# Scalar-engine tiles written out, silu's table loaded ahead, and a later wait for the ternary weights, in a macaron block on one core

## The chip, the cores and the metric

One core of a Trainium2 chip runs the whole program in one launch. Times are device microseconds of that core, from launch to end. The engines are TensorE (PE; its weight loads are listed as PEld), VectorE (DVE), ScalarE (ACT), GpSimd (POOL) and SyncE (SP, which here only issues transfers). Each runs its own instruction stream in order and waits for the others on semaphores.

## The reference

Six residual steps over x of 2 x 512 tokens with 256 features, all in float32:

```python
x = x + 0.5 * L0_ffn(layernorm(x))     # stage 0: silu(gate) * up, width 704, int weights (w - 128) * scale
x = x + L0_attn(layernorm(x))          # stage 1: random-feature attention
x = x + 0.5 * L0_ffn(layernorm(x))     # stage 2
x = x + 0.5 * L1_ffn(layernorm(x))     # stage 3: width 1024, ternary weights, rms norm of h
x = x + L1_attn(layernorm(x))          # stage 4: state-space mixing, 64 heads
x = x + 0.5 * L1_ffn(layernorm(x))     # stage 5
```

The feed-forward step of the first layer takes `silu(gate * s_gate) * (up * s_up)`, where gate and up are products with integer weights less 128; its down product is scaled by `s_down`. The ternary weights of the second layer are made on the chip: for every group of 64 weights in bfloat16 the mean of their absolute values is a scale, each weight is rounded to -1, 0 or 1 times that scale, and the result goes through `w + (w_hat - w)`.

## The kernel before

X lies in on-chip memory for the whole program. A feed-forward stage goes over the hidden width in tiles of 128: six tiles in stages 0 and 2, eight in stages 3 and 5. The weights of a tile are copied by POOL into one of two slots of `ring` (line 364). Each engine has its own loop of two tiles per turn (`Fori`), and a tile goes like this:

- PE, `gate_up` (line 433): for each half of the tokens (n = 0, 1) eight matmuls of 512 columns into the banks 4+2n (gate) and 5+2n (up). It waits for `ring_gu` and, for each half, until DVE has taken the tile before out of the same banks (`h_ready`).
- ACT: silu of the gate bank (line 489), with the scale `sGU` of the tile in the first layer; then, in the first layer, the copy of a slice of ternary weights to bfloat16 (line 592, `ternary_copy`); then the high part HH of each half of h, rounded for PE (line 497); in the first layer two copies that widen the ternary scales (lines 597 and 598), in the second the squares for the rms norm (line 501).
- DVE: h = up * silu(gate) (line 535); in the first layer the slice's group sums (line 606, which waits for `q_copy`), its negation (line 607) and its scales (611, 613); the low part HL of h (line 542); in the first layer four steps that choose the ternary values (lines 625 to 631).
- PE, `down` (line 454): 16 matmuls of 256 columns with HH and HL into the banks 0 to 3. PE does gate/up of tile c+1 ahead of down of tile c.
- POOL: copies for the next tile (line 364), each after PE has used the slot, and between them two additions that round the slice (lines 636 and 639), or in the second layer the sums of the squares (line 376).

Ahead of the tiles stand layer norm (DVE lines 301 to 311, POOL 318), 16 transposes (PE 326) and the split of x into XH (ACT, line 333) and XL (DVE, line 341). Behind them, in the first layer, DVE scales the four result banks and adds them to X (lines 556 and 559), after the last `down`. Between the stages all engines meet in a barrier.

The ternary slices are six in stage 0 and six in stage 2. Their raw weights arrive in `QW` by DMA: the first part is issued by SP at the start of the kernel, behind x, W0, sGU and sD (lines 1810 to 1817). ACT waits for them (`w1_loaded`) ahead of its first tile. Stage 3 begins with turning the ternary weights (PE 652 and 655, ACT 661). Semaphores that count through a loop are compared with a register in a loop and with a constant outside one.

The table loads of ACT are not in the source; they are placed ahead of an activation whose function may not be in the tables at hand. The silu of the stages has such a load at line 489. The table at the start of the kernel is loaded at line 333, and stage 1 uses Sqrt and Sin, stage 4 Exp, Ln and Silu, some of them with one-column activations into `warm` that bring a load forward.

Of the kernel before, what the change touches and what calls it, by code (L numbers as in the profile page):

```python
# [19 lines left out]
ACT = mybir.ActivationFunctionType  # L20
# [69 lines left out]
def macaron(nc, a, stages=6):  # L90
    ctx = ExitStack()
    with ctx:
        def sb(name, shape, dt=fp32):
            return ctx.enter_context(nc.sbuf_tensor(name, shape, dt))
# [3 lines left out]
        def sem(name):  # L98
            if name not in sems:
                sems[name] = ctx.enter_context(nc.semaphore(name))  # L100
            return sems[name]
# [13 lines left out]
        ones = sb("ones", [P, P])  # L115
# [3 lines left out]
        sGU = sb("sGU", [P, 2, J0])  # L119
# [6 lines left out]
        warm = sb("warm", [P, 2])  # L126
# [349 lines left out]
        def ffn_scalar(act, stage):  # L476
            c0, J = J_OF[stage]
            layer = 0 if J == J0 else 1
            if stage == 3:
                ternary_scalar(act)  # L480
            for n in range(2):
                ln_split_scalar(act, stage, n)

            def tile(c, j, par):
                t = Ticks(act, c, [0, -2] + ([-2 * J0 - 1] if layer else [-1]))
                for n in range(2):
                    act.wait_ge(sem(f"gu_ready{n}"), t.at(0))
                    act.nop(nofuse=True)
                    act.activation(SG[:, n, :], ps[:, 4 + 2 * n, :], ACT.Silu,
                                   scale=1.0 if layer else sGU[:, 0, ds(j, 1)]).then_inc(sem(f"sg_ready{n}"), 1)  # L490
                if layer == 0:
                    ternary_copy(act, j, par, t)
                for n in range(2):
                    act.wait_ge(sem(f"h_ready{n}"), t.at(0))
                    if n == 0:
                        act.wait_ge(sem("down_done"), t.at(-2))
                    act.activation(HH[:, par, n * HALF:(n + 1) * HALF], H32[:, n, :],
                                   ACT.Copy).then_inc(sem(f"hi_ready{n}"), 1)
                    if layer:
                        act.wait_ge(sem(f"sq_added{n}"), t.at(-2 * J0 - 1))  # L500
                        act.activation(SQ[:, n, :], H32[:, n, :], ACT.Square).then_inc(sem(f"sq_ready{n}"), 1)
                if layer == 0:
                    ternary_wide(act, t)

            if layer == 0:
                act.wait_ge(sem("w1_loaded"), 16 if stage == 0 else 48)
            with act.Fori(0, J // 2) as k:
                for par in range(2):
                    tile(c0 + 2 * k + par, 2 * k + par, par)

        def ffn_vector(dve, stage):
            c0, J = J_OF[stage]
            layer = 0 if J == J0 else 1
# [5 lines left out]
            for n in range(2):  # L519
                ln_split_vector(dve, stage, split, n)  # L520
            if stage == 0:
                dve.wait_ge(sem("w0_loaded"), 48)
                dve.tensor_scalar(W0F[:, 1:J0, :], W0[:, 1:J0, :], -ZERO_POINT, None,
                                  ALU.add).then_inc(sem("w0_made"), 1)
                vs.step(dve.tensor_scalar(sD[:, :], sD[:, :], 0.5, None, ALU.mult))
                vs.wait(dve)
# [62 lines left out]
        def ternary_copy(act, j, par, t):  # L589
            act.wait_ge(sem("q_done"), t.at(-2))  # L590
            act.nop(nofuse=True)
            act.activation(QB[:, par, :], QW[:, ds(j, 1), :].squeeze(1), ACT.Copy).then_inc(sem("q_copy"), 1)
# [510 lines left out]
        class Turn:  # L1103
# [23 lines left out]
            def tile(self, b, n):  # L1127

                return self.value(2, n - b * UNITS)
# [675 lines left out]
        @block.sync  # L1805
        def _(sp):
            rows = a["x"].rearrange("(t p) d -> p t d", p=P)
            for n in range(2):
                half = slice(n * TILES // 2, (n + 1) * TILES // 2)
                sp.dma_start(X[:, half, :], rows[:, half, :]).then_inc(sem(f"x_loaded{n}"), 16)  # L1810
            sp.dma_start(W0[:, 0, :], a["w0"][:, 0, :]).then_inc(sem("w0_first"), 16)
            sp.dma_start(sGU[:, :, :], a["s_gu"]).then_inc(sem("w0_loaded"), 16)
            sp.dma_start(W0[:, 1:J0, :], a["w0"][:, 1:J0, :]).then_inc(sem("w0_loaded"), 16)
            sp.dma_start(sD[:, :], a["s_down"].unsqueeze(0).broadcast_to([P, DIM])).then_inc(sem("w0_loaded"), 16)

            early = J0 * NS // C1
            sp.dma_start(QW.rearrange("p s e -> p (s e)").rearrange("p (r c) -> p r c", c=C1),
                         a["w_gu"].rearrange("(r p) c -> p r c", p=P)[:, 0:early, :]).then_inc(sem("w1_loaded"), 16)
            barrier(sp, 1)

            sp.dma_start(WQ, a["wqkv"]).then_inc(sem("wa_loaded"), 16)
            sp.dma_start(WOA, a["wo"]).then_inc(sem("wa_loaded"), 16)
            sp.dma_start(BQ, a["bqkv"].unsqueeze(0).broadcast_to([P, QKV])).then_inc(sem("wa_loaded"), 16)
            sp.dma_start(BO, a["bo"].unsqueeze(0).broadcast_to([P, DIM])).then_inc(sem("wa_loaded"), 16)
            sp.dma_start(CS2, a["cos"]).then_inc(sem("wa_loaded"), 16)
            sp.dma_start(SN2, a["sin"]).then_inc(sem("wa_loaded"), 16)
            sp.wait_ge(sem("bd_zero"), 1)
            for h in range(NKV):
                sp.dma_start(BD[h * HD:(h + 1) * HD, h * RF:(h + 1) * RF], a["randT"]).then_inc(sem("wa_loaded"), 16)
            if stages > 1:  # L1830
                att_sync(sp)
            barrier(sp, 2)
            rest = QW.rearrange("p s e -> p (s e)")
            late = (R1 - early) * C1
            sp.dma_start(rest[:, 0:late].rearrange("p (r c) -> p r c", c=C1),
                         a["w_gu"].rearrange("(r p) c -> p r c", p=P)[:, early:R1, :]).then_inc(sem("w1_loaded"), 16)
            sp.dma_start(rest[:, late:late + R2 * C2].rearrange("p (r c) -> p r c", r=R2),
                         a["w_pr"].rearrange("(r p) c -> p r c", p=P)).then_inc(sem("w1_loaded"), 16)
            barrier(sp, 3)
            barrier(sp, 4)  # L1840
            if stages > 4:
                mix_sync(sp)
            barrier(sp, 5)
            rows = a["out"].rearrange("(t p) d -> p t d", p=P)
            for q in range(4):
                pair = slice(2 * q, 2 * q + 2)
                sp.wait_ge(sem("out_ready"), 2 * (q + 1))
                sp.dma_start(rows[:, pair, :], X[:, pair, :]).then_inc(sem("out_stored"), 16)
            sp.wait_ge(sem("out_stored"), 16 * 4)
# [177 lines left out]
```

## Time and profile before

Median of three runs 939.8 us (939.5 to 943.56). The profiled execution took 938.87, its span from first to last instruction is 937.1.

| stage, us of the span | length | PE busy | DVE busy | ACT busy | POOL busy | clock of PE |
|---|---|---|---|---|---|---|
| 0, start and tiles (0 to 70) | 70.0 | 42.7 | 55.2 | 32.0 | 25.4 | 0.89 |
| 1, attention (70 to 150) | 80.0 | 58.5 | 56.5 | 39.8 | 4.3 | 0.82 |
| 2 (150 to 212) | 62.0 | 42.3 | 53.2 | 30.8 | 22.8 | 0.91 |
| 2, its tiles (166 to 205) | 39.0 | 31.0 | 36.0 | 27.0 | 16.1 | 0.99 |
| 3 (212 to 262) | 50.0 | 47.3 | 28.6 | 31.2 | 31.1 | 0.97 |
| 3, its tiles (221.5 to 261) | 39.5 | 39.4 | 20.6 | 22.9 | 25.6 | 1.00 |
| 4, preparation (262 to 322) | 60.0 | 35.8 | 33.4 | 24.8 | 19.9 | 0.72 |
| 4, mixing (322 to 870) | 548.0 | 532.7 | 437.9 | 438.0 | 151.9 | 0.99 |
| 5 (870 to 937) | 67.1 | 52.6 | 38.7 | 33.6 | 37.2 | 0.88 |

The clock is what was granted to PE, as a share of 2.4 GHz; 0.50 is 1.2 GHz. A busy share is an average over a stage: which wait ends last inside the stage has to be read from the timeline. Idle time is put down to the engine or transfer that came last. "issue" is idle time for which the profile shows no releaser.

### The profile page before, as it was taken

How to read it: one execution, taken by the hardware profiler on the slowest of the kernel's cores; microseconds unless marked ns; L12 is line 12 of the kernel's file. 1: busy time of each engine (PE TensorE's matmuls, PEld its weight loads, DVE VectorE, ACT ScalarE, POOL GpSimd, SP SyncE). 2: the span in 40 equal slices, each digit the busy share in tenths (PEclk: the TensorE clock that was granted, in tenths of full speed). 3: DMA queues.
4: the chain of work that ended last, by engine and by line, in shares of the span. 5: the costliest groups of instructions: out<-in, count | busy, mean ns of one | idle time of the engine just before them, and what ended most of it. 6: DMA issues, size and time to landing. Idle time of an engine off the chain costs nothing.

```text
span 937.1 us, 18407 instructions
## 1 busy us (share of the span) xinstructions
PE 811.8 (87%) x5360; PEld 674.1 (72%) x5360; DVE 703.4 (75%) x1296; ACT 630.1 (67%) x1082; POOL 292.6 (31%) x292
## 2 busy tenths in 40 slices
PE   4957676858957589999999999999999999999696
PEld 3744465757854468888888888888888888887485
DVE  5897955896465467887878888788787887887654
ACT  3643751746525578787887878878788787885373
POOL 2431001344743212222222223322222222222465
PEclk9988879989977699999999999999999999999798
DMA  6003551000010322222222223222222222221001
GB/s 219 1 0 80 82 77 68 0 1 1 0 45 0 84 77 85 76 92 76 88 74 79 92 76 90 82 76 86 76 87 74 79 92 74 88 64 35 1 0 45
DMA packets 72340, 59.05 MB, mean 63 GB/s; under 512 B 37681, under 2 KB 53809, under 8 KB 72177
## 3 DMA queue, kind: packets, MB, share of 16 engines
q1 hardware_dynamic: 70940, 57.08, 20.9%
q10 hardware_dynamic: 1364, 1.53, 0.7%
q8 instruction: 19, 0.31, 0.1%
q14 instruction: 17, 0.13, 0.1%
HBM read 54.13 MB, written 4.46 MB: 63 GB/s over the span
## 4 chain that ended last, share of the span: by engine, by line
PE 61%; ACT 5%; issue 5%; DVE 4%; POOL 1%; ACTq 1%; POOLq 1%; DVEq 0%
PE ps L1392 19%; PE ps L1449 12%; PE ps L1440 7%; PE ps L433 5%; PE ps L1430 5%; PE ps L1413 3%; PE ps L1421 3%; PE ps L454 2%; ACT arena L1530 2%; PE ps L1350 1%; POOL arena L376 1%; PE ps L326 1%; ACT W L661 1%; DVE X L570 1%; DVE stats L301 1%
## 5 line engine op out<-in xcount | busy, mean ns | idle before, releaser
L1713 DVE SCALAR_TENSOR_TENSOR arena<-ps,arena 128x511 f32<-128x511 f32 (+2 forms) x192 | 143.8, 749 | 83.3 <-ACT arena L1524 67.8
L1670 POOL TENSOR_TENSOR arena<-arena 128x512 f32<-128x512 f32 x64 | 81.5, 1273 | 216.6 <-DVE arena L1721 203.9
L1652 POOL TENSOR_TENSOR HL<-arena,HH 128x512 fp32r<-128x512 f32 x64 | 69.8, 1092 | 189.4 <-DVE arena L1721 168.6
L1449 PE MATMUL ps<-arena 128*128 128x256 f32 x512 | 127.4, 391 | 0.6 <-DVE arena L1763 0.6
L1392 PE MATMUL ps<-XH,HH 128*128 128x512 f32 x256 | 113.8, 445 | 3.6 <-POOL HL L1652 3.6
L1530 ACT ACTIVATE arena<-ps 128x512 f32<-128x512 f32 x128 | 75.9, 593 | 54.0 <-PE ps L1413 54.0
L1449 PEld LDWEIGHTS ps<-arena 128*128 128x128 f32 x512 | 91.6, 188 | 22.8 <-DVE arena L1763 6.7
L433 PE MATMUL ps<-XH,ring 128*128 128x512 f32 x224 | 90.4, 404 | 16.0 <-DVE arena L535 14.3
L1392 PE MATMUL ps<-XL,HH 128*128 128x512 f32 x256 | 101.4, 396 | 0.0
L1392 PE MATMUL ps<-XH,HL 128*128 128x512 f32 x256 | 101.1, 395 | 0.0
L1430 PE MATMUL ps<-arena 128*128 128x128 f32 x768 | 96.1, 275 | 1.4 <-DVE arena L1742 1.4
L1430 PEld LDWEIGHTS ps<-arena 128*128 128x128 f32 x768 | 91.3, 191 | 1.7 <-issue 1.6
L433 PE MATMUL ps<-XL,ring 128*128 128x512 f32 x224 | 88.7, 396 | 0.0
L1721 DVE TENSOR_TENSOR arena<-arena 128x512 f32<-128x512 f32 x128 | 87.5, 685 | 0.0
L1732 DVE TENSOR_TENSOR arena<-arena 128x384 f32<-128x384 f32 (+2 forms) x192 | 69.9, 420 | 17.8 <-ACT arena L1560 17.8
L1440 PE MATMUL ps<-arena 128*64 128x128 f32 x1024 | 70.5, 279 | 0.6 <-DVE ssq L1697 0.6
L1524 ACT ACTIVATE arena<-ps,arena 128x512 f32<-128x512 f32 x64 | 49.8, 778 | 30.9 <-PE ps L1392 28.9
L433 PEld LDWEIGHTS ps<-XH,ring 128*128 128x128 f32 x224 | 42.9, 192 | 28.4 <-DVE arena L535 12.4
L454 PE MATMUL ps<-ring,HH 128*128 128x256 f32 x224 | 56.4, 288 | 7.1 <-DVE HL L542 7.0
L1440 PEld LDWEIGHTS ps<-arena 128*64 128x64 f32 x1024 | 55.1, 136 | 8.8 <-DVE ssq L1697 0.7
L1413 PE MATMUL ps<-DM,ring 128*128 128x256 f32 x256 | 55.3, 298 | 5.9 <-ACT arena L1530 4.6
L1413 PEld LDWEIGHTS ps<-DM,ring 128*128 128x128 f32 x256 | 46.3, 191 | 19.5 <-ACT arena L1530 11.0
(220 smaller groups left out, 1769.0 us busy)
## 6 DMA issues: line engine op xcount, KB each, us to landing
arena<-in_w_zx SPq DMA_DIRECT2D x64, 256.0 KB, 2.9
arena<-cs_rows SPq DMA_DIRECT2D x64, 256.0 KB
arena<-in_w_out SPq DMA_DIRECT2D x64, 128.0 KB, 9.2
W<-in_w SPq DMA_DIRECT2D x1, 1920.0 KB, 9.4
arena<-in_w_gu SPq DMA_DIRECT2D x1, 1536.0 KB, 15.2
feature_rows<-arena SPq DMA_DIRECT2D x8, 192.0 KB, 2.6
arena<-feature_rows SPq DMA_DIRECT2D x24, 64.0 KB, 3.0
X<-in_x SPq DMA_DIRECT2D x2, 512.0 KB, 4.1
```

The costliest lines, as they stand in the source:

```text
L433: mm = pe.matmul(ps[:, 4 + 2 * n + g, :], ring[:, par, (2 * g + k) * P:(2 * g + k + 1) * P], part[:, k, n * HALF:(n + 1) * HALF], start=(k ...
L454: mm = pe.matmul(ps[:, t // 2, (t % 2) * DIM:(t % 2 + 1) * DIM], part[:, par, t * P:(t + 1) * P], ring[:, par, 4 * P:WCOLS], start=False, ...
L1392: mm = pe.matmul(ps[:, bank, :], w[:, par, k, col:col + P], x[:, k, front * SEQ:(front + 1) * SEQ], start=(n == 1), stop=(n == 3 * DK))
L1413: mm = pe.matmul(sides(ps[:, BD_, :])[:, s, :, :], DS[:, s, u, h, :], sides(DM[:, u, h, :])[:, s, :, :], start=True, stop=True)
L1430: mm = pe.matmul(ps[:, BPI, (dst - 1) * P:dst * P], XW[:, u % 2, n, :], GO[:, back, n, :], start=(n == parts[0]), stop=(n == parts[-1]))
L1440: mm = pe.matmul(ps[h * SP:(h + 1) * SP, BPY, c * P:(c + 1) * P], XTK[:, u % 2, c * P + h * SP:c * P + (h + 1) * SP], MM[:, u % 2, h, c * ...
L1449: mm = pe.matmul(ps[:, BO0 + c // 2, (c % 2) * DIM:(c % 2 + 1) * DIM], YG[:, u % 2, c * P:(c + 1) * P], WOS[:, u % 2, :], start=False, sto ...
L1530: act.activation(EX[:, u, h, :], ps[:, BD_, :], ACT.Exp).then_inc(sem("m_ex"), 1)
L1670: pool.tensor_tensor(YA[:, back, :], YA[:, back, :], YQ[:, u % 2, :], ALU.add).then_inc(sem("m_ya"), 1)
L1713: dve.scalar_tensor_tensor(CV[:, u, s:SEQ], ps[:, BX, 0:SEQ - s], CVP[:, ds(t.tile(front, u), 1), TAPS - 1 - s:TAPS - s].squeeze(1), CV[:, ...
L1721: dve.tensor_tensor(MM[:, u, h, :], EX[:, u, h, :], GM[:, front * CHUNKS:(front + 1) * CHUNKS, :].rearrange("p c i -> p (c i)"), ALU.mult) ...
L1732: ins = dve.tensor_tensor(XW[:, u, lo:lo + n, :].rearrange("p c (h e) -> p c h e", h=2), blocks(XTK[:, u, 0:n * P]), D6[:, front, lo:lo + ...
```

## The change

It touches the ACT program of the feed-forward stages and two semaphores of stage 0. Each stage begins with a one-column silu into `warm`, after a wait for the constants. The tiles are written out in Python, so ACT has no loop in a feed-forward stage, and its waits compare with constants. The wait for the ternary weights goes from ahead of the tiles to the slice copy of tile 0 of stages 0 and 2. The scale table sGU gets a semaphore of its own, for which ACT waits ahead of the tiles of stage 0 and DVE ahead of its zero-point step.

```diff
@@ ffn_scalar
             layer = 0 if J == J0 else 1
+            act.wait_ge(sem("const_ready"), 1)
+            act.activation(warm[:, 0:1], ones[:, 0:1], ACT.Silu)
             if stage == 3:
                 ternary_scalar(act)
...
                 if layer == 0:
+                    if j == 0:
+                        act.wait_ge(sem("w1_loaded"), 16 if stage == 0 else 48)
                     ternary_copy(act, j, par, t)
...
-            if layer == 0:
-                act.wait_ge(sem("w1_loaded"), 16 if stage == 0 else 48)
-            with act.Fori(0, J // 2) as k:
-                for par in range(2):
-                    tile(c0 + 2 * k + par, 2 * k + par, par)
+            if stage == 0:
+                act.wait_ge(sem("scales_loaded"), 16)
+            for j in range(J):
+                tile(c0 + j, j, j % 2)
@@ ffn_vector
             if stage == 0:
-                dve.wait_ge(sem("w0_loaded"), 48)
+                dve.wait_ge(sem("w0_loaded"), 32)
+                dve.wait_ge(sem("scales_loaded"), 16)
@@ sync
-            sp.dma_start(sGU[:, :, :], a["s_gu"]).then_inc(sem("w0_loaded"), 16)
+            sp.dma_start(sGU[:, :, :], a["s_gu"]).then_inc(sem("scales_loaded"), 16)
```

## Rows read from the trace of the kernel before

**Rows 1.** Groups of ACT: line engine op names shapes xcount | busy us, mean ns | idle before
```profile
L489 ACT ACT_TABLE_LOAD x10 | 12.8, 1283 | 13.8 <-PE ps L433 7.9 <-DMA arena<-in_w_gu 5.8
L1588 ACT ACTIVATE warm<-ones 128x1 f32<-128x1 f32 x32 | 6.5, 203 | 0.4
```

**Rows 2.** Timeline of ACT, stage 0: start us, us, engine line op [idle before <-releaser]
```profile
19.36 1.28 ACT L489 ACT_TABLE_LOAD   x1 [5.85 <-DMA arena<-in_w_gu]
20.66 1.27 ACT L489 ACTIVATE arena<-ps,sGU 128x512 f32<-128x512 f32 x2
21.81 0.63 ACT L592 ACTIVATE arena<-arena 128x512 bf16 x1
```

**Rows 3.** DMA issues by line: xcount, KB, median us from issue to landing
```profile
arena<-in_w_gu SPq DMA_DIRECT2D x1, 1536.0 KB, 15.2
...
sGU<-in_s_gu SPq DMA_DIRECT2D x1, 6.0 KB, 6.4
```

**Rows 4.** Timeline of all engines, start of stage 0
```profile
15.33 0.39 PE L433 MATMUL ps<-XL,ring 128*128 128x512 f32 x1
...
16.75 0.28 DVE L525 TENSOR_SCALAR sD<-sD 128x256 f32<-128x256 f32 x1
16.90 1.52 POOL L364 CAST ring<-W 128x512 fp32r<-128x512 f32 x3 [4.33 <-DVE W L523]
...
17.14 0.39 PE L433 MATMUL ps<-XL,ring 128*128 128x512 f32 x1
...
22.94 0.67 DVE L606 TENSOR_REDUCE arena<-arena 128x8 f32<-128x512 bf16 x1
```

**Rows 5.** Stretches: us, busy us (instructions) of each engine, PE clock, DMA share, GB/s
```profile
17.60:22.40 4.80, 0.00 (x0) 0.00 (x0) 0.78 (x2) 3.03 (x4) 0.82 (x2) 0.78 0.03 8
22.40:26.80 4.40, 4.38 (x10) 3.51 (x11) 4.00 (x10) 2.82 (x6) 0.00 (x0) 0.50 0.01 2
```

**Rows 6.** DVE's product: its group in stage 0, its waits (13 to 36), stage 2
```profile
L535 DVE SCALAR_TENSOR_TENSOR arena<-ps,sGU,arena 128x512 f32<-128x512 f32 x12 | 8.5, 746 | 6.5 <-ACT arena L489 6.0 <-issue 0.6
...
DVE arena L535 <- ACT arena L489: 6.0, 2, 4.6
...
L535 DVE SCALAR_TENSOR_TENSOR arena<-ps,sGU,arena 128x512 f32<-128x512 f32 x12 | 8.4, 744 | 3.9 <-ACT arena L489 3.7 <-issue 0.2
```

**Rows 7.** Timelines of PE, ACT and DVE, start of stage 2
```profile
163.71 0.39 PE L433 MATMUL ps<-XL,ring 128*128 128x512 f32 x1
...
164.25 1.28 ACT L489 ACT_TABLE_LOAD   x1 [2.38 <-PE ps L433]
...
166.46 1.41 DVE L535 SCALAR_TENSOR_TENSOR arena<-ps,sGU,arena 128x512 f32<-128x512 f32 x2 [3.34 <-ACT arena L489]
167.79 0.68 DVE L606 TENSOR_REDUCE arena<-arena 128x8 f32<-128x512 bf16 x1
```

**Rows 8.** Timeline of DVE: the first result bank of stages 0 and 2
```profile
63.24 0.69 DVE L556 TENSOR_TENSOR arena<-ps,sD 128x512 f32<-128x512 f32 x1 [0.71 <-PE ps L454]
...
205.82 0.69 DVE L556 TENSOR_TENSOR arena<-ps,sD 128x512 f32<-128x512 f32 x1 [0.37 <-PE ps L454]
```

**Rows 9.** Timelines of PE and ACT: first matmul and last silu, stages 3 and 5
```profile
221.59 0.47 PE L433 MATMUL ps<-XH,ring 128*128 128x512 f32 x1 [1.34 <-DVE XL L341]
...
262.77 0.60 ACT L489 ACTIVATE arena<-ps 128x512 f32<-128x512 f32 x1 [1.21 <-PE ps L433]
...
880.49 0.58 PE L433 MATMUL ps<-XH,ring 128*128 128x512 f32 x1
...
923.06 0.60 ACT L489 ACTIVATE arena<-ps 128x512 f32<-128x512 f32 x1 [1.22 <-PE ps L433]
```

**Rows 10.** Timelines of POOL and DVE, the fifth tile of stage 0
```profile
51.81 1.17 POOL L639 TENSOR_TENSOR QV<-arena 128x512 bf16 x1 [0.20 <-POOL arena L636]
...
52.02 1.11 DVE L607 TENSOR_SCALAR arena<-arena 128x512 bf16<-128x512 bf16 x1
```

**Rows 11.** Timeline of ACT, entry of the mixing stage
```profile
325.67 0.78 ACT L1524 ACTIVATE arena<-ps,arena 128x512 f32<-128x512 f32 x1 [1.81 <-issue]
```

## The prediction

> **What bounds the kernel now.** I began with the groups of ACT by line and form, because every edit but one sits on ACT. Ten table loads are charged to the silu of the feed-forward stages (line 489), 1283 ns each [rows 1]. Ten loads in 28 tiles, written as 14 loop turns of two: none in the first ternary-layer stage (stage 3), one per turn in stages 0, 2 and 5 (3 + 3 + 4). The 12.8 us are the most that the loads could be worth; what they are worth depends on who waits.
>
> Next the timeline of the start of stage 0. ACT stands idle until 19.36, released by the DMA of the ternary weights, then loads the table, and starts the first silu at 20.66 [rows 2]. That DMA takes 15.2 us from its issue, early in the kernel, to its landing [rows 3]. PE had finished both halves of its first gate/up tile long before: the eighth matmul starts at 15.33, the sixteenth at 17.14 [rows 4]. PE then does nothing from 17.6 to 22.4 and runs the next 4.4 us at a granted clock of 0.50 (1.2 GHz) [rows 5]. So the first tile waits for weights that its silu doesn't read.
>
> Third, who sets the pace after that. In stages 0 and 2 each tile also rounds a slice of ternary weights, and DVE is busy almost throughout. DVE's product (line 535) waits 6.0 us for ACT in all of stage 0, and all 6.0 lie in two waits before 36 us; in stage 2 it waits 3.7 us [rows 6], of which 3.34 stand before its first product [rows 7]. So the table loads of the second and third loop turns are covered by DVE: in stage 0 entirely, in stage 2 but for 0.39 us. In stages 3 and 5 PE sets the pace: the table of stages above has it busy 39.4 of the 39.5 us of stage 3's tiles, against 31.0 of 39.0 in stage 2.
>
> **Part 1: the wait at the first copy (stage 0).** After the change the first silu waits for PE and for the small scale table. That table is issued ahead of the large weights and landed 6.4 us after its issue against 15.2 for the ternary weights [rows 3], so some 9 us or more before 19.36: no wait. In stage 2, where nothing else is awaited, ACT starts on the first half 0.54 us after the start of PE's eighth matmul (163.71 and 164.25 [rows 7]); so silu 0 starts at 15.33 + 0.54 = 15.87 and silu 1 at 17.14 + 0.54 = 17.68. DVE is occupied by the scaling of sD until 16.75 + 0.28 = 17.03 [rows 4], so the first product runs from about 17.05 to 17.8 (0.74), the second from 18.4 to 19.1. POOL's copies of the second ring slot begin at 16.90, three in 1.52 us [rows 4], the one that PE needs first being over after a third or so of that, by 17.5. So PE goes on at about 17.85 in place of 22.42, after a rest of a quarter of a microsecond in place of 4.9.
>
> What is late next is the copy of the ternary slice (line 592), which now has the DMA wait in front of it. It starts where the load started, 19.36, takes 0.63 [rows 2], and DVE's reduction of that slice (line 606) follows at about 20.05. It started at 22.94 [rows 4]: DVE's chain comes forward by **2.89 us**. Behind the waiting copy on ACT stand the two copies of the high part (line 497), needed by PE's down matmuls; they end at about 21.2 and the low part at 22.5, while PE is busy with gate/up until 21.5 (17.85, and twice the 1.81 us between the eighth matmul and the sixteenth). So PE waits about 1 us there, which costs nothing: DVE is the slower one.
>
> What else comes back is the slow clock. Stage 0 and stage 2 run the same code on tiles of the same shape; from the first reduction to the first scaling of the result (line 556) stage 0 takes 63.24 - 22.94 = 40.30 us and stage 2 takes 205.82 - 167.79 = 38.03 [rows 4, 7, 8]. The difference, **2.27 us**, lies in the first two tiles of stage 0, where silu waits for a PE at half clock. With PE resting only briefly I take all of it back. Stage 0: 2.89 + 2.27 = **5.16**. Bounds: 2.9 if the slow stretch or a collision takes the place of the gain, and 6.2 if the tiles of stage 0 meet POOL one microsecond better than those of stage 2 do. I take 5.16, since stage 2 is a measured pattern of the same work.
>
> The semaphores of the scale table and of the zero-point step: the big weights and sD are waited for as before, and the table lands earlier than both. Nothing.
>
> **Part 2: silu's table ahead.** In stage 0 the load comes in place of the one at the kernel's start, long before ACT's first activation; in stage 2 and 5 it runs right behind the barrier, where ACT waits until DVE has normalised and PE has transposed the first tokens, with one activation of a single column, 203 ns [rows 1]. That work hides it: DVE's statistics and PE's transposes take longer than 1.28 + 0.20 = 1.5 us, which is what each would cost uncovered. In stage 3 only the activation is added, ahead of the turning of the ternary weights, where ACT waits for PE. Nothing.
>
> Stage 5: compare it with stage 3, the same code without a load. From PE's first gate/up matmul to the last silu: 923.06 - 880.49 = 42.57 against 262.77 - 221.59 = 41.18 [rows 9]. Of the 1.39, 0.11 is a first matmul of 0.58 in place of 0.47; the rest, **1.28**, is one table load. There are four loads in the stage, so three are already hidden. Once PE is never kept waiting it moves as a block, and the end of the stage with it. Gain 1.28, bounds 1.1 and 1.4.
>
> Stage 2: silu 0 moves from 165.54 to 164.25, but silu 1 needs PE's sixteenth matmul, which starts at 163.71 + 1.81 = 165.52: so silu 1 at about 166.05, its product 0.7 later at 166.75 and the reduction behind that (0.66 later, as in 167.79 - 166.46 for two products of 0.67) at 167.35 in place of 167.79 [rows 7]. Gain 0.44, say **0.5**, on the chain of DVE, not 1.28. The 0.39 of the later turn I count as 0.1, because the collision below eats it: together **0.6**. Bounds 0 and 1.7 (all of the load and of the later wait).
>
> The collision: DVE's negation of the slice (line 607) started at 52.02 and took 1.11 us, where the same shape had been done in much less; POOL worked from 51.81 for 1.17 us [rows 10], and DVE ended 0.15 after it. A DVE that comes 0.3 us sooner to such a place waits 0.3 us longer. The Trainium skill states this as a rule (SBUF — State Buffer, section "Who interferes with whom"): the port pair that DVE and GpSimd share is an exclusive lock, held for the whole instruction. By that rule the in-loop part of stage 2 is worth nothing; without it the sum would be 0.3 larger.
>
> **Part 3: the tiles written out.** ACT's register work goes from in front of line 489 and 592. It lies in ACT's waiting time, so nothing. Straight code may have a price of its own, the rival below.
>
> **Sum.** 5.16 + 0.6 + 1.28 = 7.0 us. The profiled execution took 938.87 (span 937.1 and 1.8 around it), so 931.8. The median of the runs shown is 939.8, 0.9 above it; the runs after should scatter likewise, and I put **932.2**.
>
> **Rivals.**
> *A, the clock or POOL keeps the second part of stage 0.* PE still has to rest about a microsecond for the first down matmuls and then 1.5 us for DVE, and POOL's rounding now falls on other DVE instructions. For it: every delay of DVE by POOL is as large as the gain in question. Against: in stage 2 PE is idle 8 of 39 us as well, and its clock there is 0.99 (the table of stages). Gain 2.9 + 0 + 1.28 = 4.2, time 934.7.
> *B, loads stay.* The program's loads aren't written by hand, so one might still stand before the first silu of a stage. In stage 0 it would be hidden by the wait for PE or the DMA; stages 2 and 5 would keep theirs. Gain 5.2, time 933.7. Against it: stage 3 has none, since silu's table was already there.
> *C, slower.* ACT's code grows from 14 loop turns to 28 tiles fetched once each. The price of a stop for instructions can be read where ACT first enters the mixing stage's code: 1.81 us idle ended by nothing but issue [rows 11]. If each stop falls on a silu, PE or DVE waits for it. One or two give 933.6 to 935.4; four use up the gain, and from seven on the kernel is slower by more than 0.5% (931.8 + 12.7 = 944.5). Against: the attention stage is straight code for ACT and its idle time never ends by issue.
> *D, a switch costs more than its load.* The load at 19.36 is followed by silu at 20.66, 1.30 later, with nothing between [rows 2], and stage 5 against stage 3 gives 1.28. Against that pair of rows stands a price of the Trainium skill (ScalarE: Activation LUTs, section "What ACT_TABLE_LOAD costs"): 1283 ns and a drain of about 1380 ns. The rows agree with the first figure and show no second one. As a mechanism of this kernel, a second load's length hidden in each of the heads of stages 2 and 5 gives 1.28 twice more: 929.2.
>
> **How the numbers follow.** Forecast 0.66; A 0.16; B 0.06; C 0.08, of which 0.02 for the slower end; D 0.04. The forecast's own spread is 2 us either way (1 from POOL's meetings, 1 from the runs' scatter). The range 929.3 to 936.3 takes in A, B and one or two stops of C and leaves D's lower edge and the rest of C out. A measurement of this kernel tells 0.5% (4.7 us) from no change, so faster means below 935.1. Forecast, B and D lie below it, and of A two thirds, of C a quarter: 0.82 faster, 0.15 the same, 0.03 slower.
>
> **What would show it.** Right: silu of stage 0 starts near 15.9 and 17.7, the slice copy near 19.4, PE has no long rest after 17.6 and clock about 1.0 from 22.4 to 26.8; line 606 first at 20.05 and line 556 first near 58.1; four loads fewer of ACT in the loop of stage 5 with PE's second tile starting without a rest; no load charged to line 489. Wrong: the reduction early but line 556 not (A); loads at 164 or 882 (B); idle time of ACT ended by issue inside a feed-forward stage (C). A change in stages 1, 3 or 4 would contradict the whole reading: they should keep their lengths within a few tenths.

## The result, and the profile after

The changed kernel takes 938.04 us as the median of 18 runs (932.14 to 941.39, mean 937.62); the kernel before, run beside it 18 times, 941.63 (939.48 to 947.7). The ratio is 0.9946, 95% interval 0.9932 to 0.996: 5.1 us faster (3.8 to 6.4). The forecast was 932.2 in a range of 929.3 to 936.3. The direction was right; the time lies outside the range, above it.

The profiled execution of the changed kernel took 932.14, span 930.1, against 938.87 and 937.1 of before. These two executions differ by 7.0 us of span, what the forecast's sum said. The timed runs do not: their medians are 3.6 us apart, their means 4.8 (942.46 and 937.62). Most of this document is about that gap.

The start of stage 0 after, timeline of ACT, PE, POOL and DVE (start us, us, engine line op, operands, idle before and its releaser). Line numbers after the edit are two to four higher: silu 491, slice copy 596, high part 501, DVE's product 539, reduction 610, scaling of the result 560.

```profile
13.60 0.98 PE L433 MATMUL ps<-XH,ring 128*128 128x512 f32 x1
...
16.29 0.69 ACT L491 ACTIVATE arena<-ps,sGU 128x512 f32<-128x512 f32 x1 [2.77 <-PE ps L433]
...
17.49 0.75 DVE L539 SCALAR_TENSOR_TENSOR arena<-ps,sGU,arena 128x512 f32<-128x512 f32 x1 [0.45 <-DVE sD L529]
...
18.11 0.69 ACT L491 ACTIVATE arena<-ps,sGU 128x512 f32<-128x512 f32 x1 [1.13 <-PE ps L433]
...
18.30 0.50 PE L433 MATMUL ps<-XH,ring 128*128 128x512 f32 x1 [0.29 <-DVE arena L539]
...
18.95 0.63 ACT L596 ACTIVATE arena<-arena 128x512 bf16<-128x512 f32 x1 [0.16 <-DMA arena<-in_w_gu]
...
19.62 0.69 DVE L610 TENSOR_REDUCE arena<-arena 128x8 f32<-128x512 bf16 x1
...
57.52 0.69 DVE L560 TENSOR_TENSOR arena<-ps,sD 128x512 f32<-128x512 f32 x1 [0.76 <-PE ps L454]
```

Against [rows 2, 4, 8]: silu starts at 16.29, released by PE, where 19.36 had been the DMA and a table load behind it; PE's rest between its first and second tile is 0.29 us instead of 4.9; the DMA wait now releases the slice copy alone; the reduction comes at 19.62 instead of 22.94 and the first scaling at 57.52 instead of 63.24. The stretch at half clock is gone (stretches: us, busy us of each engine, PE clock, DMA share, GB/s):

```profile
17.00:22.00 5.00, 4.71 (x21) 3.58 (x20) 3.88 (x9) 3.54 (x7) 1.48 (x3) 1.00 0.06 19
22.00:27.00 5.00, 4.42 (x28) 3.82 (x27) 4.67 (x10) 2.91 (x5) 2.50 (x3) 1.00 0.00 0
```

Clock 1.00 (2.4 GHz) in both, where [rows 5] have 0.78 and 0.50. The groups of ACT hold no load in a feed-forward tile, only one ahead of each of three feed-forward stages:

```profile
L480 ACT ACT_TABLE_LOAD x3 | 3.8, 1283 | 2.4 <-issue 2.4
```

Stage 5 after, timelines of PE and ACT:

```profile
874.77 0.58 PE L433 MATMUL ps<-XH,ring 128*128 128x512 f32 x1
...
878.62 0.49 PE L433 MATMUL ps<-XH,ring 128*128 128x512 f32 x1
...
916.02 0.60 ACT L491 ACTIVATE arena<-ps 128x512 f32<-128x512 f32 x1 [1.21 <-PE ps L433]
```

From PE's first matmul to the last silu: 916.02 - 874.77 = 41.25, against 42.57 before and 41.18 in stage 3 [rows 9].

Stage 2 after starts with a PE at half clock:

```profile
156.53 0.99 PE L433 MATMUL ps<-XH,ring 128*128 128x512 f32 x1
...
157.32 0.62 PE L433 MATMUL ps<-XL,ring 128*128 128x512 f32 x1
...
161.23 0.69 ACT L491 ACTIVATE arena<-ps,sGU 128x512 f32<-128x512 f32 x1 [1.12 <-PE ps L433]
```

The stretch of those first matmuls, columns as above:

```profile
152.34:157.34 5.00, 5.00 (x21) 3.70 (x20) 4.28 (x7) 2.05 (x2) 2.12 (x5) 0.50 0.12 48
```

The granted clock was 0.50 (1.2 GHz), with PE busy throughout.

Stage lengths of all traces, each counted from a stage's first statistics instruction of DVE (line 301) to that of the next, the last one to the span's end; stage 3 ends where stage 4's first statistics stand:

| trace | 0 | 1 | 2 | 3 | 4 | 5 |
|---|---|---|---|---|---|---|
| before | 65.63 | 83.00 | 58.81 | 62.55 | 596.30 | 66.41 |
| after | 59.86 | 83.08 | 58.87 | 62.48 | 596.38 | 65.03 |
| e1 before again | 64.21 | 84.99 | 59.88 | 62.50 | 596.28 | 66.31 |
| e2 after again | 59.62 | 82.94 | 58.86 | 62.48 | 596.32 | 65.01 |
| e3 stage 0 only | 58.85 | 90.22 | 59.96 | 62.55 | 600.57 | 65.92 |
| e4 stages 2, 3, 5 only | 64.84 | 88.29 | 58.81 | 63.16 | 595.48 | 65.58 |
| e7 as e3 | 59.46 | 83.96 | 59.99 | 62.56 | 600.50 | 65.88 |
| e8 rounding first | 58.38 | 84.86 | 58.37 | 63.38 | 597.24 | 64.97 |
| e9 e3, code shifted | 60.24 | 86.69 | 60.72 | 63.23 | 595.60 | 66.83 |
| e10 before, code shifted | 64.09 | 87.41 | 58.84 | 63.13 | 597.67 | 65.94 |
| e11 unrolled only | 62.66 | 85.13 | 58.87 | 63.08 | 596.93 | 64.98 |
| e12 wait only | 60.71 | 88.77 | 58.81 | 62.52 | 596.28 | 66.53 |

### The profile page after: what moved, and what is told of

Read it like the earlier page. It is cut to its first block, busy times and chain, and to the rows that moved or that the text cites. A ratio compares the mean times of both kernels' runs of the same rounds, so it can differ in the third digit from the quotient of the medians.

```text
span 930.1 us, 18298 instructions
## 1 busy us (share of the span) xinstructions
PE 811.7 (87%) x5360; PEld 673.9 (72%) x5360; DVE 701.2 (75%) x1296; ACT 620.3 (67%) x1078; POOL 290.1 (31%) x292
## 4 chain that ended last, share of the span: by engine, by line
PE 61%; ACT 5%; issue 5%; DVE 4%; POOL 1%; ACTq 1%; POOLq 1%; DVEq 0%
PE ps L1396 19%; PE ps L1453 13%; PE ps L1444 7%; PE ps L433 6%; PE ps L1434 5%; PE ps L1417 3%; PE ps L1425 3%; PE ps L454 2%; ACT arena L1534 2%; POOL arena L376 1%; PE ps L1354 1%; PE ps L326 1%; ACT W L665 1%; DVE X L574 1%; DVE stats L301 1%
## 5 line engine op out<-in xcount | busy, mean ns | idle before, releaser
L1444 PEld LDWEIGHTS ps<-arena 128*64 128x64 f32 x1024 | 55.1, 136 | 8.8 <-DVE ssq L1701 0.7
L1396 PEld LDWEIGHTS ps<-XH,HH 128*128 128x128 f32 x256 | 48.5, 190 | 15.6 <-issue 9.0
```

The costliest lines, as they stand in the source:

```text
L1396: mm = pe.matmul(ps[:, bank, :], w[:, par, k, col:col + P], x[:, k, front * SEQ:(front + 1) * SEQ], start=(n == 1), stop=(n == 3 * DK))
L1444: mm = pe.matmul(ps[h * SP:(h + 1) * SP, BPY, c * P:(c + 1) * P], XTK[:, u % 2, c * P + h * SP:c * P + (h + 1) * SP], MM[:, u % 2, h, c * ...
```

## The experiments

### e1 and e2: the same two kernels once more

No edit.

> The kernel before, run as if it were a changed one, to see what its executions scatter by and with what granted clock. Theory T1 (the change is worth 7.0 us, and the timed runs of both kernels scatter with PE's clock): ratio to itself 1.000 within 0.15%, executions from 939 to 947 us, the longer ones at a lower mean clock (0.93 against 0.939). Rival T2 (after the change PE's clock falls more often): here a mean clock of 0.935 or more in most executions, above what the changed kernel showed (0.927 to 0.939, middle 0.930).

> The changed kernel unaltered, for a second trace and more timed runs. T1: 7.0 us less than before at the same clock, ratio 0.9925 to 0.995, and the trace shows stage 0 shorter by 5.7 us, stage 5 by 1.3 us, stage 2 by 0 to 0.6 us, and no other stage changed by more than its clock explains. T2: at least 2 us more in one stage that the change does not touch (attention, the preparation of stage 4 or the mixing), with a lower granted clock there than in the trace of the kernel before.

Measured: the kernel before again 942.39 (939.53 to 945.88, 12 runs), ratio 0.9993 (0.9971 to 1.0014); the kernel after again 936.62 (931.63 to 940.89, 12 runs), ratio 0.9937 (0.9912 to 0.9961). The kernel before repeats itself, as T1 expected, and the middle of its mean clocks is 0.9345, so that T2's condition (0.935 or more in most executions) is not met. The second trace of the kernel after has T1's lengths too: 59.62 in stage 0 and 65.01 in stage 5. Executions of one kernel scatter over 5 to 11 us in sets of 12 to 35. In the 18 runs of the kernel after, the time goes with PE's mean granted clock over the span: 0.939 in the fastest (932.1), 0.935 to 0.937 from 933.7 to 935.1, 0.928 to 0.932 from 935.6 to 939.6, 0.929 and 0.927 at 940.8 and 941.4. The place is the attention stage, most of all its tail: over the stage the clock is 0.83 in the traces of before and after (83.0 and 83.1 us), and 0.74 in e3's (90.2 us). Stretches of the kernel before, its first trace:

```profile
130.03:140.03 10.00, 7.55 (x170) 6.05 (x168) 4.67 (x6) 7.84 (x18) 0.00 (x0) 0.86 0.37 45
140.03:150.03 10.00, 8.50 (x105) 7.12 (x102) 2.73 (x5) 1.72 (x4) 0.00 (x0) 1.00 0.01 2
```

and the same place (60 to 80 us into the stage) in e12, whose attention stage is the old code:

```profile
125.19:135.19 10.00, 8.54 (x143) 7.15 (x145) 5.46 (x7) 6.56 (x16) 0.00 (x0) 0.67 0.49 56
135.19:145.19 10.00, 10.00 (x111) 8.76 (x102) 1.54 (x3) 2.55 (x6) 0.00 (x0) 0.55 0.01 2
```

PE is never idle in the second line and gets through 111 matmuls in 10 us at 0.55 of the clock; the stage takes 88.77 us instead of 83.00, with not an instruction changed. The profiled executions of before and of after, and e2's, have the short pattern (83.0, 83.1, 82.9); the other nine whole traces have 84.0 to 90.2.

### e3 and e4: the change in two halves

e3 has the change in stage 0 alone:

```
 if stage == 0:                     # ffn_scalar
     act.wait_ge(sem("const_ready"), 1)
     act.activation(warm[:, 0:1], ones[:, 0:1], ACT.Silu)
 ...                                # in the tile, at c == 0: wait for w1_loaded, 16
 if stage == 0:
     act.wait_ge(sem("scales_loaded"), 16)
     for j in range(J):
         tile(c0 + j, j, j % 2)
     return
```

e4 is the rest: loop and early wait stay in stage 0; stages 2, 3 and 5 are written out, with the load ahead.

> Only stage 0 is changed (its table load ahead, its tiles written out, the wait at the first slice copy); stages 2, 3 and 5 keep their loops, their loads and the wait ahead of the tiles. T1: 5.7 us less than before (ratio 0.994), loads at line 489's place in stages 2 and 5 (seven in all). T2: the same 5.7 us in the stage, and part of it lost later: 3.5 to 4.5 us by the timed runs.

> Stage 0 as before (wait for the ternary weights ahead of its tiles, loop, three table loads); stages 2, 3 and 5 changed. T1: stage 5 gives 1.3 us and stage 2 between 0 and 0.6, ratio 0.998 to 0.9988. T2: no gain or a loss, ratio 1.000 or above, if what the changed kernel lost against the forecast comes from the later stages.

Measured: e3 943.75 (938.66 to 945.99), ratio 1.0011 (0.9986 to 1.0036); e4 941.8 (939.36 to 944.12), ratio 0.9983 (0.9962 to 1.0004), which is -1.6 us (-3.6 to +0.4): what T1 expected, though by itself not told from nothing. e3 met neither expectation. The half that should carry 5 us seemed to carry none, although its stage 0 is 58.85 us long. The table of stages shows where it went: stage 4, whose code nothing touches, is 600.57 instead of 596.3. Timeline of ACT in e3, the second step of the mixing:

```profile
334.44 5.19 ACTq L1163 DMA_DIRECT2D DM<-cs_split  x1
...
340.67 0.63 ACT L1560 ACTIVATE arena<-arena 128x512 f32<-128x512 f32 x1 [3.62 <-issue]
```

and of before:

```profile
332.56 0.54 ACTq L1152 DMA_DIRECT2D DM<-cs_split  x1
333.13 0.25 ACTq L1152 DMA_DIRECT2D DM<-cs_split  x1
```

The same DMA issue takes 5.19 us instead of 0.54, ACT stands for 3.62 us with no releaser, and PE, which waits for ACT, starts late.

### e5 and e6: stages 0 and 1 alone

Both kernels cut after the attention stage, which then writes X out; stages 2 to 5 are left out.

> The kernel before cut off behind the attention: stages 0 and 1 only, then X is written out (stages 2 to 5 are left out, so the output is x after two steps). Its executions show how stage 0 and the attention scatter without the rest. T1 (scatter of the clock, the same for both kernels): about 155 to 163 us, as far as attention took 83 to 90 us in the traces so far. T2 (what stage 0 gives up is lost again in the attention): the same, and more executions near the short end than in the cut-off changed kernel.

> The changed kernel cut off at the same place (stages 2 to 5 left out). T1: its mean over the executions is 5.7 us below that of the cut-off kernel before (5.2 to 6.2), the scatter the same. T2: the mean is only 0 to 3.5 us below, with attention at 88 to 90 us in most executions.

Measured: 163.12 (159.96 to 164.69, 6 runs) and 159.4 (157.57 to 160.91, 6 runs). The means differ by 3.7 us, with an uncertainty of about 1.8 from their scatter (standard deviations 1.63 and 1.25, six runs each): too coarse to tell T1's 5.2 to 6.2 from T2's 0 to 3.5. The traces have stage 0 at 64.33 and 59.36. The attention stage alone scatters by enough to blur the cut kernel too.

### e7: e3 again, and e8: another order on POOL

> Stage 0 alone changed, once more, since its first runs gained nothing (943.4 us in the mean against 943.1) though its stage 0 was 6.6 us shorter. T1 needs 937 to 938 us in the mean and would call the first result chance. T2 needs 942 to 944 again, and a trace that shows the loss at a place that the changed kernel doesn't have: attention above 83 us, or a second fall of PE's clock at the start of the mixing, worth 4.3 us.

Measured 941.02 (936.61 to 945.33, 12 runs), ratio 0.9983 (0.9956 to 1.001), between what T1 and T2 had named. Stage 4 is 600.50 again, and the DMA issue takes 5.28 us:

```profile
328.67 5.28 ACTq L1163 DMA_DIRECT2D DM<-cs_split  x1
...
334.99 0.63 ACT L1560 ACTIVATE arena<-arena 128x512 f32<-128x512 f32 x1 [3.71 <-issue]
```

So it belongs to this version and is no accident of one execution.

e8 is the kernel after with POOL's rounding of a ternary slice put ahead of its copies for the next ring slot in stages 0 and 2:

```
                     if layer:
                         squares(c, t)
+                    else:
+                        ternary_round(pool, pool.snap(c), par, t)
                     ffn_ring(pool, j, layer, par, new, True)
-                    if not layer:
-                        ternary_round(pool, pool.snap(c), par, t)
```

> The changed kernel with one more edit: in stages 0 and 2 POOL does its two rounding additions of a slice ahead of the copy of the down weights. They then start about 1 us earlier against DVE's tile, so that DVE's small steps (lines 611 to 617) wait less for the port. If DVE's waits for POOL set the pace of those stages, 0.4 to 0.8 us per tile in 10 tiles, 4 to 8 us less in stages 0 and 2 together; if PE's down weights become late instead, no gain or a loss. T1: the gain shows in the timed runs too (930 to 933 us). T2: less than half of it does.

Measured 936.05 (933.69 to 940.6, 8 runs), ratio 0.9938 (0.9907 to 0.9968). Stage 0 is 58.38 and stage 2 58.37 us, 1.5 and 0.5 under the kernel after, not the 4 to 8 together that had been expected if DVE's waits for POOL set the pace, and the time can't be told from that of the kernel after.

### e9 and e10: is it where the code lies?

```
+            if stage == 0:
+                for _ in range(64):          # e9, on e3; e10: 72, on the kernel before
+                    act.wait_ge(sem("const_ready"), 1)
```

> Stage 0's part of the change alone, as in the two runs before, with 64 waits on a semaphore that is long set put at the very start of ACT's stream. They compile to 32 instructions, run before ACT has its first real work (10.8 us), and move every later ACT instruction 32 places on: the first DMA issue of the mixing's second step stands at place 381 instead of 349 of ACT's compiled stream. Theory P (the 5.2 us that this DMA issue took in both runs of the stage 0 kernel is a stop for instructions whose place depends on where the code lies): the issue takes 0.54 us as in the kernel before, stage 4 is 596.3 us instead of 600.5, stage 0 stays at 59.5, and the time is 4.2 us under that of the stage 0 kernel, some 937.5 (0.995 of the kernel before). Rival Q (the long issue comes from this version's logic or timing, not from the place of the code): issue 5.2 us and stage 4 600.5 again, time some 941.7. Of stage 0 itself both expect nothing.

> The kernel before with nothing of the change, but 72 such waits at the start of ACT's stream: 36 instructions, after which the first DMA issue of the mixing's second step stands at place 349, where it is in the stage 0 kernel. Theory P: this issue takes about 5.2 us where the kernel before has 0.54, stage 4 becomes 600.5 us instead of 596.3, and the time is some 4.2 us over the kernel before (1.0045 of it, about 946); stages 0, 2 and 5 as before (64.5, 59, 66.3). Rival Q: the long issue doesn't appear, stage 4 stays at 596.3, ratio 1.000.

Measured: e9 937.57 (930.21 to 941.5, 11 runs), ratio 0.994 (0.9911 to 0.997). e10 946.29 (942.2 to 950.32, 11 runs), ratio 1.0029 (1.0007 to 1.0051). Timeline of ACT in e9, then in e10:

```profile
333.97 0.54 ACTq L1166 DMA_DIRECT2D DM<-cs_split  x1
334.54 0.26 ACTq L1166 DMA_DIRECT2D DM<-cs_split  x1
```

```profile
333.00 5.59 ACTq L1155 DMA_DIRECT2D DM<-cs_split  x1
...
339.63 0.63 ACT L1552 ACTIVATE arena<-arena 128x512 f32<-128x512 f32 x1 [4.31 <-issue]
```

Thirty-two more instructions at the start take the stop out of e3 and give back its gain. Thirty-six put the same stop into the kernel before, at the same DMA issue, once that stands at place 349 of ACT's compiled stream (its instructions counted from 0) as in e3 and e7. It stands at 313 in the kernel before and in e12, at 381 in e9, 395 in e4, 432 in the kernel after and e8, 433 in e11, and in none of them does it take more than 0.54 us. PE's wait for ACT there, timelines of PE of before and of e10:

```profile
335.74 0.66 PE L1421 MATMUL ps<-ident,arena 128*128 128x128 f32 x4 [2.79 <-ACT arena L1549]
```

```profile
340.31 1.11 PE L1424 MATMUL ps<-ident,arena 128*128 128x128 f32 x4 [7.21 <-ACT arena L1552]
```

7.21 - 2.79 = 4.4 us. e10's stage 4 is only 1.4 longer than that of the kernel before, and not the 4.2 expected, since in this execution the mixing's first step came 3.1 us sooner after the stage's start (55.1 us against 58.2 from the first statistics to that DMA issue, at a clock of 0.73 against 0.69). From that DMA issue to the end of stage 4 it is 542.2 to 542.6 us in e3, e7 and e10, and 536.9 to 538.5 in the nine other whole traces. The time says +2.7 us (0.7 to 4.8). The expected 4.2 is inside that interval, near its upper end. Theory P stands on the two traces: same stop at the same place with other code ahead of it, and none with the same logic 32 places further. What they show is that the place decides; that ACT waits there for instructions is the likely reading, and no row names what it waits for.

The Trainium skill (Runtime: NRT & Kernel Launch, section "Instruction fetch mechanics") says that an engine's instructions are refilled in blocks and that the cost of crossing a block's boundary is "mostly hidden". Whether it is such a boundary is not shown by any run here; if it is, these rows don't agree: 4.4 us of PE's time were not hidden.

The stop of 1.81 us at the mixing's entry [rows 11], on which the forecast had built rival C's price, is another thing. All whole traces have it (1.17 to 2.10), wherever its instruction stands (places 298 to 418), so its place in the stream does not make it. Its cause stays open.

### e11 and e12: the load and the wait apart

e11 is the kernel after with ACT's wait for the ternary weights back ahead of the tiles. e12 has ACT's loop and its loads as before, with the wait moved to the slice copy (met once in each turn) and sGU's own semaphore as in the change:

```
# e11, against after                         # e12, in the tile of the loop
- if j == 0:        (in the tile)            + if par == 0:
-     act.wait_ge(sem("w1_loaded"), ...)     +     act.wait_ge(sem("w1_loaded"), ...)
...                                            ternary_copy(act, j, par, t)
+ if layer == 0:    (ahead of the tiles)
+     act.wait_ge(sem("w1_loaded"), ...)
...
  for j in range(J):
```

> The change without its moved wait: ACT's tiles written out and silu's table loaded ahead, but ACT waits for the first ternary weights before its first tile, as in the kernel before. Theory (the moved wait makes most of stage 0's gain, the loads out of the loop make stage 5's): the first silu of stage 0 comes at about 19.4 (the wait ends, no load behind it) and the slice copy at about 20.5, the 1.30 us of the load being won and the rest not; stage 0 is 1.3 to 2.5 us shorter than the before's 64.3, so 62 to 63; stage 5 is 65.0 instead of 66.3; the time is about 3 us under the kernel before, 0.997 of it. Rival (the loads' places make the whole gain and the wait nothing): stage 0 at 59.5 as in the full change, ratio 0.994. Second rival (the loads were hidden in stage 0, the wait makes all of it): stage 0 at 64.3, ratio 0.9986.

> The change's moved wait alone: the loop kept, with its table load in each pass, and the waits of ACT and DVE moved as in the change. Theory: silu's table load falls behind the first gate's arrival (15.8 to 16.3), so the first silu of stage 0 comes at about 17.6, 1.3 later than in the full change, and the slice copy at about 19.5 to 20.2; stage 0 is 60.5 to 61.5 us instead of 59.5 (full) and 64.3 (before); stages 2 and 5 as before (59 and 66.3); time 3 to 4 us under the kernel before, 0.996 to 0.997 of it. Rival (the load's place makes the gain): stage 0 near 64, ratio 1.000. Its ACT stream has the length of the kernel before, so that theory P expects no long DMA issue in the mixing's second step.

Measured: e11 938.74 (936.5 to 940.54, 8 runs), ratio 0.9959 (0.9935 to 0.9983); e12 938.5 (933.8 to 943.0, 11 runs), ratio 0.9953 (0.9929 to 0.9977). Timeline of ACT and DVE in e11, then in e12:

```profile
18.63 1.27 ACT L491 ACTIVATE arena<-ps,sGU 128x512 f32<-128x512 f32 x2 [4.95 <-DMA arena<-in_w_gu]
...
20.91 0.68 DVE L610 TENSOR_REDUCE arena<-arena 128x8 f32<-128x512 bf16 x1
```

```profile
16.41 1.28 ACT L489 ACT_TABLE_LOAD   x1 [2.82 <-PE ps L433]
17.70 1.27 ACT L489 ACTIVATE arena<-ps,sGU 128x512 f32<-128x512 f32 x2
19.11 0.63 ACT L595 ACTIVATE arena<-arena 128x512 bf16 x1
...
19.99 0.67 DVE L609 TENSOR_REDUCE arena<-arena 128x8 f32<-128x512 bf16 x1
```

Put side by side, stage 0 follows the first reduction: it starts at 19.62, 19.99, 20.91 and 22.94 in after, e12, e11 and before, and the stage takes 59.9, 60.7, 62.7 and 65.6 us. It is an order and not one for one: the five traces with the old stage 0 differ by 1.5 us. The wait alone brings 3 to 5 us of stage 0 and leaves a load in front of silu (1.28, then silu at 17.70, as forecast at 17.6). The load ahead, with the tiles written out, brings 2 to 3: silu starts when the transfer lands. Each rival that gave one of the two everything is out, since neither stage 0 is 59.5 or 64.3 long. The two gains overlap: counted from the stage's start and against the mean of the five old traces (18.2 us), the reduction comes 1.9 us sooner in e11 and 2.7 in e12, but 3.3 with both (mean of five). In stage 5 e11 has the whole gain and e12 none (64.98 and 66.53). The times, -3.9 and -4.4 us with over 2 us of uncertainty each, allow this and could not have shown it.

No run has the loop without its loads, or the tiles written out with loads in them. Stage 3 stands in for that: there the loop had no load, and from PE's first matmul to the last silu it takes 41.1 to 41.2 us in all twelve whole traces, looped or written out. So writing the tiles out is worth nothing there by itself, which speaks for the loads' place as the cause elsewhere.

## Why the prediction failed, step by step

**The base and the scatter: the step that failed.** The forecast took the sum off one profiled execution (938.87), added 0.4 because the median of three runs was near, and allowed 1 us for "the runs' scatter". So its base was 932.2 + 7.0 = 939.2. The kernel before has means of 942.3 to 943.1 in the four sets of 18 to 35 runs beside the experiments and the result, and 942.6 in its own twelve (e1); its first profiled execution was at the fast end, with the short clock pattern in the attention stage. The term called 1 us measures 6 to 11 us from end to end for these two kernels, and the median of a set moves by 1 to 2 with it (the kernel after: 938.04, then 936.62).

**The gain's size, 7.0, failed beside it.** In the runs of the result the means are 942.46 and 937.62. The miss of 5.4 between 937.62 and 932.2 is 3.3 of base and 2.2 of gain (7.0 against 4.8; the ratio says 5.1). By the medians the miss is 5.8 and splits the other way, 2.4 and 3.4, so the split is rough. Either error alone would have stayed in the range (942.5 - 7.0 = 935.5; 939.2 - 4.8 = 934.4); a range of 3 us either way had no room for both.

The chances do not follow from their own parts either: 0.66, 0.06 and 0.04, two thirds of 0.16 and a quarter of 0.08 make 0.89 for faster, where the forecast says 0.82.

**Stage 0, forecast 5.16.** By its steps: silu 16.29 and 18.11 for 15.87 and 17.68, 0.42 late, because PE's first matmul took 0.98 us; slice copy 18.95 for 19.36, as the transfer landed 0.4 sooner; reduction 19.62 for 20.05; PE back at 18.30 for 17.85, rest 0.29 as said; first scaling 57.52 for 58.1. The wait of 1 us that PE was to have ahead of its first down matmuls did not come. Against the profile of before the stage lost 5.77. Over the five traces with the old stage 0 (64.1 to 65.6, mean 64.6) and five with the new one unshifted (58.9 to 59.9, mean 59.4) it is 5.2. The sum stands; its two terms were off in opposite directions, which is luck. The reduction, forecast 2.89 sooner, came 3.3 sooner both in the pair and in the means. The stretch from reduction to first scaling, forecast 2.27 shorter, shrank by 2.4 in the pair but by 1.8 in the means of the same traces (40.1 and 38.3).

That all of the second term is the clock is not shown. Stretches of e1, for comparison with [rows 5], and the ends of its interval, timeline of DVE:

```profile
17.00:22.00 5.00, 1.58 (x7) 1.04 (x6) 1.29 (x3) 3.36 (x5) 1.57 (x3) 0.97 0.04 13
22.00:27.00 5.00, 5.00 (x16) 4.00 (x16) 4.57 (x12) 2.76 (x5) 0.00 (x0) 0.69 0.01 2
```

```profile
22.21 0.67 DVE L606 TENSOR_REDUCE arena<-arena 128x8 f32<-128x512 bf16 x1
...
62.48 0.69 DVE L556 TENSOR_TENSOR arena<-ps,sD 128x512 f32<-128x512 f32 x1 [1.25 <-PE ps L454]
```

The same kernel had a clock of 0.69 after the rest instead of 0.50, and yet the interval is 40.27 us against 40.30. e12, which has no half clock there, takes 39.10. And stage 2 with its loop, the forecast's yardstick at 38.03, takes 37.6 to 39.2 over seven traces.

**Stage 2, forecast 0.6.** The pair of profiled traces gives nothing: 58.81 and 58.87, since PE began its tiles at half clock after the change (0.99 and 0.62 for the first two matmuls) and full speed came only with the third. Where PE starts at full clock, the forecast's step is there. Timelines of PE, ACT and DVE in e11, then PE's first matmul in the kernel before:

```profile
161.19 0.47 PE L433 MATMUL ps<-XH,ring 128*128 128x512 f32 x1
...
163.36 0.69 ACT L491 ACTIVATE arena<-ps,sGU 128x512 f32<-128x512 f32 x1 [1.91 <-PE ps L433]
...
166.59 0.68 DVE L610 TENSOR_REDUCE arena<-arena 128x8 f32<-128x512 bf16 x1
```

```profile
162.01 0.47 PE L433 MATMUL ps<-XH,ring 128*128 128x512 f32 x1 [0.34 <-ACT XH L333]
```

Counted from that matmul, silu 0 starts 2.17 us later in e11 where it had been 3.53 (165.54), and the reduction 5.40 later where it had been 5.78 [rows 7]; e4 and e8 have the same to 0.02. That is about one load (1.36 us) for silu and 0.38 for the reduction. The forecast wrote 0.44, but its own addends (166.75 + 0.66 = 167.41 against 167.79) give 0.38. Over all traces the stage takes 58.8 to 60.7 with the loop (seven, mean 59.6) and 58.8 to 58.9 written out (after, e2, e4, e11): 0.7 on average, though three of the seven with the loop are as short as those without.

**Stage 5, forecast 1.28.** First matmul to last silu 42.57 became 41.25, which is 1.32. Over the traces the stage takes 66.3 with loads inside and 65.1 without. Mechanism and size are right.

**Stages 1, 3 and 4: no change.** In the pair they differ by less than 0.1. The forecast said that a change there would contradict the whole reading. For stage 4 that was too strong: e3 and e10 change it by 1 to 4 us through nothing but the count of ACT instructions ahead. The full change was spared, and no argument of the forecast had said so.

**The rivals.** A is out (the scaling followed the reduction). B is out (no load in a tile of the kernel after). D, two more loads' length, would need 2.6 us that no stage shows; ACT's silu comes 1.29 us after its load's start in e12, as in [rows 2]. C was near in kind and wrong in place: a stop that depends on where the code lies exists, but in the mixing stage, once, with 4.4 us of PE's time behind it, and only in e3, e7 and e10; in the written-out tiles ACT's idle time never ends by issue.

**What stays open.** The stage lengths sum to 5.2 + 0.7 + 1.2 = 7.1 us of gain; the timed ratios give 5.1 (3.8 to 6.4) and 5.9 (3.7 to 8.3). The first interval excludes 7.1, the second does not. The clocks on record narrow this down. A straight-line fit of time on mean clock over the 30 executions of the kernel after and 96 of the kernel before that have one gives 0.6 us for every 0.001 of clock, and a gain of 6.3 us at equal clock (standard error 0.3); the plain means (937.1 and 942.9) differ by 5.8. So some 0.6 us of the gap would be a slightly lower clock after the change (0.9328 against 0.9338 in the mean). That difference is hardly larger than its uncertainty (0.0008), and no run tells whether an earlier end of stage 0 changes the clock pattern of the attention stage or whether this is chance. The fit is no experiment, and the rest, 0.8 us, is open. Nor is it shown why the pattern has several forms.

## What to carry to other kernels

Add the stages up from one profile, but take the base and the width of the range from many timed executions: three runs and one trace can all lie at one end, here by some 3 us of 940. Where half of a change brings nothing, compare the lengths of the stages that it does not touch before doubting the half that it does. A change that adds or removes instructions on an engine moves all later ones, and a few idle instructions at its start tell whether a new stop comes from logic or from place.

Moving a wait down to the instruction that needs the data, and moving a load to where the engine is idle anyway, brought the reduction forward by 2.7 and 1.9 us alone and by 3.3 together: cost them jointly, by what is late next.

## What the runs showed that was not expected

- One DMA issue of ACT grew from 0.54 to 5.2 to 5.6 us with the place of the code (349 of the compiled stream in all three cases), and PE waited 4.0 us longer in e3 and 4.4 in e10.
- PE's granted clock in the tail of the attention stage differs between executions of the same code: 70 to 80 us into the stage it is 1.00 in the kernel before and 0.50 in e3, and the stage is 83.0 and 90.2 us long.
- The first matmul of 128x512 of stage 2, at a granted clock of 0.50, takes 0.99 us and a few matmuls later one takes 0.39. Stage 0's first took 0.98 too, in a stretch that the views give a clock of 1.00. But the trace's own clock records begin only at 14.45 us there, and what lies ahead of the first record counts as 1.00; over the traces that matmul goes with the first record (0.47 us where it stands at 12.5, 0.58 at 13.45, 0.73 at 13.86, 0.94 to 0.99 at 14.4 to 14.9). So it very likely ran at half clock, and the 0.42 us by which silu came late in stage 0 is the clock's.
- DVE's negation of a slice (line 611 after, 607 before) takes from 0.28 to 1.26 us in the same form: 0.28 where POOL does nothing. All 96 that took over 0.4 us in the fourteen traces began while POOL was in a rounding addition, and each ended 0.15 us after it.
